# First experts: results scattered by pair in the loop, read back by plain transfers

### What is the reference?

```python
xf = x.reshape(-1, Dx)
logits = xf @ router_w.T + router_b
probs = jax.nn.softmax(logits, axis=-1)
top_w, top_e = jax.lax.top_k(probs, 2)
top_w = top_w / jnp.sum(top_w, axis=-1, keepdims=True)
def body(acc, params):
    W1, W2, W3, gm, bt, eid = params
    h = jax.nn.silu(xf @ W1.T) * (xf @ W3.T)
    y = h @ W2.T
    mu = jnp.mean(y, axis=-1, keepdims=True)
    var = jnp.var(y, axis=-1, keepdims=True)
    yn = (y - mu) / jnp.sqrt(var + LN_EPS) * gm + bt
    coeff = jnp.sum(jnp.where(top_e == eid, top_w, 0.0), axis=-1)
    return (acc + coeff[:, None] * yn, None)
```

### What was edited?

The rows of a tile are no longer stored by place: GpSimd scatters them by an indirect DMA to the row of their pair (first choices in rows 0 to 2047, second choices in 2048 to 4095, unused places to rows of their own behind). The row number is the table that gives the token of each place, less one; VectorE works it out in six more small operations. In GpSimd's queue the scatter of tile j stands behind the gather of tile j + 20, and the gathers may run 10 tiles ahead of TensorE's turning in place of 6. Both kinds share the three semaphores. Behind the last scatter SyncE reads `results` back by eight plain transfers, two for each group.

```diff
+        stt(R.aside, c("iota", SORTED), float(P), c("token", 1).broadcast_to([P, SORTED]), ALU.mult, ALU.add).then_inc(dve.link(), 1)
+        dve.settle()
+        ts(R.aside, R.aside, float(2 * TOKENS), None, ALU.add).then_inc(dve.link(), 1)
         dve.wait_ge(S("gathered"), 0)
...
+        stt(R.goal, M.bank(7)[:, 0:SORTED], 0.5, R.aside, ALU.is_lt, ALU.mult).then_inc(dve.link(), 1)
+        dve.settle()
+        stt(R.goal, M.bank(7)[:, 0:SORTED], -1.0, R.goal, ALU.add, ALU.add).then_inc(dve.link(), 1)
+        dve.settle()
+        nc.vector.tensor_copy(R.goal_of.bitcast(I32), R.goal).then_inc(S("tables").up(), 1)
...
-    PAIRS, CHUNK, MOVES, AHEAD = 2 * TILES, 8, 3, 6
+    PAIRS, CHUNK, MOVES, AHEAD, BEHIND = 2 * TILES, 8, 3, 10, 20
...
             tiles = slice(4 * g, 4 * g + 4)
-            for n in range(8 * g, 8 * g + 8):
-                dve.wait_ge(S(move(SORTED + n)), (SORTED + n) // MOVES)
+            dve.wait_ge(S(f"fetch_moved{g}"), fetched(g) + 1)
...
+    def nth_fetch(j):
+        return j + max(0, j - BEHIND)
+
+    def nth_put(j):
+        return BEHIND + 1 + 2 * j if j + BEHIND < SORTED else SORTED + j
+
+    def wait_moved(engine, n):
+        if n >= 0:
+            engine.wait_ge(S(f"rows_moved{n % MOVES}"), n // MOVES)
...
-        for j in range(SORTED):
-            pool.wait_ge(S(move(j)), j // MOVES - 1)
-
-            pool.wait_ge(S("turned"), j - AHEAD)
-            at = bass.IndirectOffsetOnAxis(ap=R.token_of[:, j:j + 1].bitcast(U32), axis=0)
-            nc.gpsimd.indirect_dma_start(xs[:, j, :], None, M.dram["tokens"], at).then_inc(S(move(j)).up(), 16)
-        pool.wait_ge(S("y_moved"), GROUPS + NORMS - 1)
-        for n in range(PAIRS):
-            i, k = divmod(n, 2)
-            pool.wait_ge(S(move(SORTED + n)), (SORTED + n) // MOVES - 1)
-            at = bass.IndirectOffsetOnAxis(ap=R.place_of[:, k * TILES + i:k * TILES + i + 1].bitcast(U32), axis=0)
-            nc.gpsimd.indirect_dma_start(back[:, k, i, :], None, M.dram["results"], at).then_inc(S(move(SORTED + n)).up(), 16)
-
-    def store(q):
-
-        sp.wait_ge(S("mixed"), q)
-        t = slice(tiles_of(q)[0], tiles_of(q)[-1] + 1)
-        nc.sync.dma_start(by_rows(M.dram["results"])[:, t, :], xs[:, t, :]).then_inc(S("y_moved").up(), 16)
+        for n in range(SORTED + BEHIND):
+            j = n
+            if j < SORTED:
+                wait_moved(pool, nth_fetch(j) - MOVES)
+
+                pool.wait_ge(S("turned"), j - AHEAD)
+                at = bass.IndirectOffsetOnAxis(ap=R.token_of[:, j:j + 1].bitcast(U32), axis=0)
+                nc.gpsimd.indirect_dma_start(xs[:, j, :], None, M.dram["tokens"], at).then_inc(moved(nth_fetch(j)), 16)
+            j = n - BEHIND
+            if j >= 0:
+                pool.wait_ge(S("tables"), 2)
+                pool.wait_ge(S("mixed"), j // 4)
+                wait_moved(pool, nth_put(j) - MOVES)
+                at = bass.IndirectOffsetOnAxis(ap=R.goal_of[:, j:j + 1].bitcast(U32), axis=0)
+                nc.gpsimd.indirect_dma_start(M.dram["results"], at, xs[:, j, :], None).then_inc(moved(nth_put(j)), 16)
...
-            q = (j - RING - 9) // 4
-            if j >= RING + 9 and (j - RING - 9) % 4 == 0:
-                store(q)
-        for q in range((SORTED - 1 - RING - 9) // 4 + 1, NORMS):
-            store(q)
+        for n in range(2 * SORTED - MOVES, 2 * SORTED):
+            wait_moved(sp, n)
+        for g in range(GROUPS):
+            t = slice(4 * g, 4 * g + 4)
+            for k in range(2):
+                rows_of = by_rows(M.dram["results"][k * TOKENS:(k + 1) * TOKENS, :])
+                nc.sync.dma_start(back[:, k, t, :], rows_of[:, t, :]).then_inc(S(f"fetch_moved{g}").up(), 16)
```

More of the change, by code:

```diff
@@ L2069, in __init__ @@
         self.token, self.token_of = M.alloc(SORTED), M.alloc(SORTED)
+        self.aside, self.goal, self.goal_of = M.alloc(SORTED), M.alloc(SORTED), M.alloc(SORTED)
 def stage_moe1(M):
@@ L2126, in pe_program @@
             if j < SORTED:
-                pe.wait_ge(S(f"rows_moved{j % MOVES}"), j // MOVES)
+                wait_moved(pe, nth_fetch(j))
                 pe.wait_ge(S("copied"), j - 2)
@@ L2290, in dve_program, with moved, fetched @@
             dve_see(M, 4 * g, 4, S("y_out"), g)
-    def move(n):
-        return f"rows_moved{n % MOVES}"
+    def nth_fetch(j):
[5 more added lines that the diff above has]
+            engine.wait_ge(S(f"rows_moved{n % MOVES}"), n // MOVES)
+    def moved(n):
+        return S(f"rows_moved{n % MOVES}").up()
+    def fetched(i):
+        return len(range(i, SORTED, RING))
     def pool_program():
@@ L3575 @@
         dram[name] = nc.dram_tensor(name + "_dram", arrays[name + "_dram"].shape, F32, kind="ExternalInput").ap()
-    for name, n in (("tokens", TOKENS), ("results", SORTED * P)):
+    for name, n in (("tokens", TOKENS), ("results", 2 * TOKENS + SORTED * P)):
         dram[name] = nc.dram_tensor(name + "_dram", (n, DIM), F32, kind="Internal").ap()
```

### Where does the old version spend its time?

How to read it: one execution, slowest core, us unless ns; L and a number is a source line. 1 busy time by engine, 2 the same in 40 slices (tenths; PEclk the granted TensorE clock), 3 DMA queues, 4 the chain that set the end, 5 groups by cost and what they waited for, 6 DMA issues and landing times.

```text
span 3861.7 us, 102257 instructions
## 1 busy us (share of the span) xinstructions
PE 3142.8 (81%) x41309; PEld 2040.7 (53%) x41309; DVE 2700.2 (70%) x7080; ACT 2240.3 (58%) x5612; POOL 1456.3 (38%) x1443
## 2 busy tenths in 40 slices
PE   6877865727776879777589999999999999999996
PEld 4544544612323546445346666666666666666664
DVE  6466666637895554589687777777777777777763
ACT  4234442426653332268557777777777777777773
POOL 0110011336671000000166556566656655656550
PEclk9989987968997989889899999999999999999996
DMA  1000002710000000000001011102010201110110
GB/s 54 1 5 1 1 12 58 221 62 0 1 0 5 2 1 1 30 1 1 30 21 31 22 31 50 31 22 60 22 31 22 60 22 31 50 31 22 31 24 19
DMA packets 50437, 108.05 MB, mean 28 GB/s; under 512 B 7360, under 2 KB 17472, under 8 KB 48176
## 3 DMA queue, kind: packets, MB, share of 16 engines
q1 hardware_dynamic: 47440, 96.33, 9.1%
q0 software_dynamic: 2528, 5.18, 0.7%
HBM read 52.27 MB, written 5.18 MB: 15 GB/s over the span
## 4 chain that ended last, share of the span: by engine, by line
PE 45%; DVE 23%; ACT 13%; issue 5%; POOL 3%; DMA 1%; POOLq 0%; SPq 0%; DVEq 0%; ACTq 0%
PE psum L3182 5%; PE psum L3128 5%; PE psum L401 5%; PE psum L3167 4%; PE psum L406 4%; PE psum L3088 4%; PE psum L1145 4%; PE psum L1998 3%; DVE scratch L3331 3%; PE psum L1199 2%; DVE xnT L3438 2%; DVE xnT L3363 2%; PE psum L3152 1%; DVE scratch L3333 1%; ACT weights L1388 1%
## 5 line engine op out<-in xcount | busy, mean ns | idle before, releaser
L3479 POOL TENSOR_TENSOR scratch<-scratch 128x512 f32<-128x512 f32 x384 | 488.7, 1273 | 434.9 <-DVE scratch L3334 434.9
L406 PEld LDWEIGHTS psum<-table,scratch 128*128 128x128 f32 (+1 forms) x2284 | 283.3, 145 | 297.3 <-issue 237.2
L3182 PE MATMUL psum<-weights,scratch 128*128 128x512 f32 x768 | 418.7, 628 | 18.7 <-ACT y L3278 11.5
L406 PE MATMUL psum<-table,scratch 128*128 128x128 f32 (+1 forms) x2284 | 369.8, 283 | 46.3 <-DVE scratch L2699 11.8
L3492 POOL TENSOR_TENSOR scratch<-scratch,xnT 128x512 f32<-128x512 f32 x384 | 401.6, 1046 | 0.0
L3331 DVE TENSOR_TENSOR scratch<-psum,xnT 128x512 f32<-128x512 f32 x384 | 264.6, 689 | 173.8 <-PE psum L3182 153.6
L3311 ACT COPY scratch<-psum 128x512 f32<-128x512 f32 x384 | 225.7, 588 | 163.8 <-PE psum L406 158.0
L3278 ACT ACTIVATE y<-psum 128x512 f32<-128x512 f32 x384 | 230.8, 601 | 120.6 <-DVE scratch L3334 108.0
L3438 DVE TENSOR_REDUCE xnT<-y 128x8 f32<-128x512 f32 x384 | 254.0, 661 | 1.4
L1145 PE MATMUL psum<-scratch 32*128 32x256 f32 (+1 forms) x2560 | 179.1, 392 | 69.3 <-DVE weights L1406 20.5
L3413 DVE TENSOR_REDUCE scratch<-psum 128x4 f32<-128x256 f32 x384 | 161.4, 420 | 73.8 <-PE psum L3152 72.3
(11 more groups left out here) (527 smaller groups left out, 7741.3 us busy)
## 6 DMA issues: line engine op xcount, KB each, us to landing
scratch<-scratch SPq DMA_DIRECT2D x96, 256.0 KB, 3.2
scratch<-experts_dram SPq DMA_DIRECT2D x47, 384.0 KB
scratch<-scratch SPq DMA_DIRECT2D x96, 128.0 KB, 3.2
weights<-layer_dram SPq DMA_DIRECT2D x6, 1357.0 KB, 9.5
weights<-layer_dram SPq DMA_DIRECT2D x6, 1356.5 KB, 6.9
scratch<-scratch SPq DMA_DIRECT2D x96, 64.0 KB, 2.9
weights<-gqa_dram SPq DMA_DIRECT2D x2, 1738.5 KB, 8.8
results_dram<-scratch SPq DMA_DIRECT2D x11, 256.0 KB
```

Of the source, the lines that this page charges most:

```text
L406: return self.nc.tensor.transpose(out, src, self.c("ident")[0:k, 0:k])
L3182: mm(raw_bank(a), window(m)[:, i * P:i * P + P], weight(m, "wqkv")[:, at:at + 512], start=True, stop=True).then_inc(S("rows_made").up(), 1)
L3479: gtt(out, out, sines, ALU.add).then_inc(S("rope_sum").up(), 1)
```

### How long did it take before?

| | us |
|---|---|
| time, median of 3 runs (lowest to highest) | 3864.39 (3860.45 to 3868.89) |
| the profiled execution, its own time | 3863.01 |
| its span in the profile | 3861.7 |
| TensorE busy in the span | 3142.8 (81%) |
| VectorE busy | 2700.2 (70%) |
| ScalarE busy | 2240.3 (58%) |
| GpSimd busy | 1456.3 (38%) |
| 47 gathers of tokens, GpSimd busy, mean | 44.7, 0.951 each |
| 32 gathers of results, GpSimd busy, mean | 31.1, 0.973 each |

### What was expected?

The loop was taken as bound by latencies, its end by GpSimd's queue; gathers and scatters to about 794, then landing, read-back and VectorE's groups gave 815 us against 825.3, a gain of 10: 3854 us, 8 in 10 between 3840 and 3872.

### Did it help?

The kernel needs nearly the same time, 0.33% less.

| | before | after |
|---|---|---|
| median, us (8 runs each) | 3863.10 | 3850.88 |
| lowest to highest, us | 3860.45 to 3868.89 | 3845.37 to 3858.43 |
| profiled execution: its time, its span, us | 3863.01, 3861.7 | 3852.00, 3850.7 |
| first gather of tokens starts, us | 658.29 | 657.57 |
| last gather of tokens starts | 750.14 | 763.86 |

The ratio of the times is 0.9967, with a 95% interval of 0.9956 to 0.9978: faster by 0.33%, or 12.2 us by the medians. In the two traces the stage ends 13.5 us earlier. The row numbers that VectorE works out (five small operations in the diff, not six) hold nothing up: the first gather of tokens starts no later than before.

The account below looks back on a forecast made before the run.

Parts of the forecast that it names:

- Pace of the queue under the loop: GpSimd's queue in the loop of products: 1.55 us an operation from about 684.05 us, 54 operations to the last gather, ending at 768.
- GpSimd paces the loop: Loop of products: with scatters between its gathers, GpSimd sets the loop's pace at about 3 us a tile.
- The tail: Behind the last gather: 20 scatters to about 794, landing 2.6 us, read-back 4, four VectorE groups of 3.66 us each; 815 us.
- The loop ends some 10 us later than before: End of the loop of products: paced by GpSimd's gathers and scatters, it ends some 10 us later than in the kernel before.
- The way to a slower time: Scatters landing late under weight loads: three operations take 6 us, last gather starts at 792, kernel 3878 us; slower given 0.20.

### Why the prediction came out, and which of its steps missed

The prediction said 3854 us, a gain of 10; measured were 3850.88 and 12.2. The main cause is the one it named: 32 gathers of results, 40 us on the path behind the loop, are gone, and of the 47 scatters that replace them only 21 run behind the last gather of tokens (26 stand between gathers, not the 27 of the prediction). From ScalarE's last rows to the next normalisation it now takes 31.5 us instead of 49.65, and the loop gives 4.6 us back; the stage ends 13.5 us earlier. GpSimd's queue still sets the end of the stage: with five of its operations in flight instead of three, which takes away its waits, the kernel took 3835.39 us, 25.3 less than the kernel before measured beside it, and the last scatter started 15.4 us earlier than in the changed kernel. In the kernel before, the same five in flight changed nothing (1.0001 of its time, 0.9991 to 1.0010).

- *Pace of the queue under the loop.* Predicted: 1.55 us an operation from about 684 us on, 54 operations, through at 768. Measured: 1.48 us (53 steps from 686.93 to 765.21 us), the last gather starting at 763.86. The mechanism was right: an operation waits for the third before it to land, and with five in flight the step is the bare issue, 1.28 us over the whole queue. The size was partly luck: 1.55 was picked between 1.25 and the 1.8 us that the row of the kernel before gives (5.4 us for three), and at 1.8 us the 54 operations would have ended 13.5 us later, which is more than the whole gain.
- *GpSimd paces the loop.* Predicted: about 3 us a tile. Measured: 2.96 us a tile over the last 26 gathers (686.93 to 763.86 us), and TensorE's last turning waits 0.86 us for its gather. This held.
- *The tail.* Predicted: 20 scatters at 1.3 us from 768 on, the last at 794 (after 19 steps the last of 20 starts at 792.7; the prediction counted 20 steps); a landing of 2.6 us, 4 us for the first plain reads, four groups of 3.66 us, 815 us in all. Measured: 1.275 us a scatter, the last at 791.16; 2.2 us, then 3.8 us to VectorE's first sum, 3.56 us a group; 811.79 us. These terms held. The 4 us were a guess: no row of the kernel before shows such a read.
- *The loop ends some 10 us later than before.* This step missed: it ended 4.6 us later. Of the difference 1.3 us is the queue (the 54 operations were through at 766.50 us instead of 768); the rest is in what the prediction put behind the last gather, for which it gives no working. And it removed the stores at no price. With all scatters moved behind the last gather the loop was 9.6 us faster than in the kernel before (last turning at 753.35 us against 762.97); a longer lead of the gathers alone, in the kernel before, left it where it was (762.69, the kernel at 1.0006 of its time). So the 9.6 us are put down to the stores; put back beside the scatters they cost the loop 8.4 us. The scatters cost the loop 14.2 us, and 14.2 less 9.6 is the 4.6. The forecast time did not go by this step: it was added up along GpSimd's queue. But the stores are in that queue's pace too: put back, they made a step 1.61 us (85.46 us for 53) instead of 1.48, and the pick of 1.55 lies between the two.
- *Stores or scatters?* Both count. With the stores put back beside the scatters the changed kernel took 3856.69 us, 5.8 more, and its stage ended 8.2 us later. With the scatters moved behind the last gather it took 3858.32 us, 7.4 more, and its stage ended 7.0 us later. Either way about half of the gain or more is lost (12.2 us by the medians, 13.5 in the traces).
- *The way to a slower time*, scatters that land so late that three operations take 6 us, did not come: three took 4.43 us by the mean (three steps of 1.48).

The Trainium skill, in "DMA: Bandwidth & Descriptors", section "Anatomy of one DMA — SWDGE (gpsimd) path", puts most of a GpSimd DMA's fixed time of about 2 us into the receipt of the write, behind which the semaphore rises. The trace agrees with the size when the loop is over: the last scatter starts at 791.16 and is waited for during 2.22 us. GpSimd itself is busy with it for 0.97 of these, so at most 1.25 us, little more than half, are left for the transfer and its receipt here.

The same page of the Trainium skill, in "Issuing engines are not separate DMA queues", says that DMAs started by ScalarE, SyncE or GpSimd all run on the same 16 DMA engines and interleave. By that, SyncE's stores can lengthen GpSimd's landings. The traces agree with it: the waits ahead of GpSimd's indirect DMAs are 43.0 us without and 51.5 us with the stores, and the scatters whose landing the trace gives take 3.5 us without and 4.0 us with them by the median. How much of the stores' price is this sharing and how much their issue ahead of the weight loads (0.43 us each, 5.2 us for twelve, by the median) was not measured apart.

### What carries over to other kernels?

Work that moves under a loop onto a queue that it fills is not hidden: it delays what stands behind it in that queue, and the gain is the difference of the two. Count the queue's operations times its bare issue time (here 94 times 1.28 us, 120 us, where the 47 gathers alone had taken 93 us). If the stage takes longer than that, look at how many operations may be in flight before anything is reordered: five instead of three brought another 13 to 15 us here, more than the 12.2 us of the change itself. And price what a change removes as carefully as what it adds: the stores that went had held the loop up by some 8 to 10 us, in part because their issue stood ahead of a weight load that TensorE waited for.

### What did the runs show of the hardware?

An indirect DMA of 128 rows of 512 bytes holds GpSimd for 0.94 to 1.01 us in most cases (1.3 us for the first of each run, up to 1.15 for some gathers of results). Where nothing holds the queue, the next one starts after 1.25 us in a row of gathers, 1.275 us in a row of scatters and 1.28 us where the two alternate. The landing varies more: 2.2 us for the last scatter, when the loop is over, and up to 5.1 us for scatters of the changed kernel, 6.3 us with the stores put back. With three in flight under the weight loads the step grew to 1.48 us; with five it stayed at 1.28. That the short ring held even the first 20 gathers, by 4.0 us, was not expected. In the kernel before five in flight brought nothing, as expected; weight loads make up the largest part, 40.8%, of the chain of its loop (664 to 765 us).
